# Mixing chain of a hybrid attention network stretched over nine steps, with the round loops unrolled

**Profile.** One profiled execution on the slowest core, in us unless ns is written; L12 is line 12 of the kernel. 1 busy time (PEld: TensorE's weight loads), 2 busy tenths in 40 slices (PEclk: granted clock), 3 DMA queues, 4 the chain that ended last, 5 costly groups with the idle time before them and its releaser, 6 DMA issues.

```text
span 283.5 us, 3728 instructions
## 1 busy us (share of the span) xinstructions
PE 253.6 (89%) x1160; PEld 194.9 (69%) x1176; DVE 176.0 (62%) x381; ACT 191.7 (68%) x291; POOL 197.6 (70%) x158
## 2 busy tenths in 40 slices
PE   6889599699988998959987799877999999999995
PEld 2568487477766886648766587656777777778773
DVE  3988768676483666455674545755556647664753
ACT  2298267978668646766667567675487975875971
POOL 2489723898758768676675867756787785986681
PEclk9999989999999999999999999999999999999999
DMA  7800000000000000000000000000001001000101
GB/s 219 366 0 3 0 1 0 2 0 0 0 1 2 0 0 0 2 1 0 0 0 0 0 0 0 0 0 0 0 2 38 0 2 37 0 0 0 39 0 37
DMA packets 5198, 5.35 MB, mean 19 GB/s; under 512 B 385, under 2 KB 4673, under 8 KB 4929
## 3 DMA queue, kind: packets, MB, share of 16 engines
q1 hardware_dynamic: 4672, 4.78, 5.0%
q10 hardware_dynamic: 512, 0.40, 0.5%
HBM read 4.14 MB, written 1.05 MB: 18 GB/s over the span
## 4 chain that ended last, share of the span: by engine, by line
PE 61%; ACT 16%; DVE 13%; issue 5%; DMA 2%; POOL 1%; another core or an unknown queue 1%; DVEq 0%; ACTq 0%; SPq 0%; POOLq 0%
PE ps L919 25%; PE ps L883 7%; PE ps L882 7%; PE ps L881 7%; ACT ah L483 4%; ACT act_buf L476 4%; PE ps L915 3%; ACT act_buf L469 3%; ACT r L459 2%; DVE side L671 2%; PE ps L796 2%; DVE side L678 2%; DMA xs<-in_x 2%; PE ps L956 2%; PE ps L819 2%
## 5 line engine op out<-in xcount | busy, mean ns | idle before, releaser
L335 POOL TENSOR_TENSOR al<-act_buf,ah 128x1024 fp32r<-128x1024 f32 x63 | 149.8, 2398 | 49.2 <-ACT ah L483 49.2
L469 ACT ACTIVATE act_buf<-ps,col_sb 128x512 f32<-128x512 f32 x64 | 43.3, 686 | 65.8 <-DVE side L678 32.4
L483 ACT CAST ah<-act_buf 128x1024 fp32r<-128x1024 f32 x63 | 66.2, 1051 | 2.6
L881 PE MATMUL ps<-xh,win_lo 128*128 128x512 f32 (+1 forms) x128 | 58.7, 459 | 7.0 <-ACT act_buf L469 7.0
L919 PE MATMUL ps<-ah,wout_lo 128*128 128x512 f32 x128 | 51.2, 400 | 0.0
L883 PE MATMUL ps<-xh,win_hi 128*128 128x512 f32 (+1 forms) x128 | 50.6, 395 | 0.0
L882 PE MATMUL ps<-xl,win_hi 128*128 128x512 f32 (+1 forms) x128 | 50.6, 395 | 0.0
L919 PE MATMUL ps<-ah,wout_hi 128*128 128x512 f32 x128 | 50.6, 395 | 0.0
L663 DVE TENSOR_SCALAR dec<-ps,col_sb 128x512 bf16<-128x512 f32 x32 | 23.9, 748 | 39.1 <-PE ps L883 39.1
L688 DVE SCALAR_TENSOR_TENSOR act_buf<-ps,col_sb,side 128x512 f32<-128x512 f32 x64 | 45.1, 747 | 3.1 <-DVE side L678 2.4
L919 PE MATMUL ps<-al,wout_hi 128*128 128x512 f32 x128 | 40.4, 396 | 0.0
(11 more groups left out here) (109 smaller groups left out, 302.4 us busy)
## 6 DMA issues: line engine op xcount, KB each, us to landing
xs<-in_x SPq DMA_DIRECT2D x4, 256.0 KB, 5.1
act_buf<-in_w_in SPq DMA_DIRECT2D x1, 1024.0 KB, 8.0
act_buf<-in_w_out SPq DMA_DIRECT2D x1, 1024.0 KB, 9.9
out_tokens<-xs SPq DMA_DIRECT2D x3, 256.0 KB, 2.3
bits<-in_bits_c SPq DMA_DIRECT2D x1, 576.0 KB, 10.8
sq_sb<-in_squares ACTq DMA_DIRECT2D x1, 256.0 KB, 5.2
out_tokens<-xs SPq DMA_DIRECT2D x2, 128.0 KB, 1.9
qk_sb<-in_q_k ACTq DMA_DIRECT2D x1, 64.0 KB, 3.5
```

The lines of the kernel that those rows point to most:

```text
L335: nc.gpsimd.tensor_tensor(al[:, a, :, :], act_buf[:, a, :, :], ah[:, a, :, :].bitcast(F32), ALU.subtract).then_inc(low_ready, 1)
L469: nc.scalar.activation(act_buf[:, t % ABUF, j, :], ps[j][:], ACT.Silu, bias=bias[:, 4 * q + j:4 * q + j + 1]).then_inc(inner_acts, 1)
L483: nc.scalar.copy(ah[:, a, :, :], act_buf[:, a, :, :]).then_inc(high_ready, 1)
L881: nc.tensor.matmul(bank, lo, rhi, start=start, stop=False)
```

**Timings so far.**

| | before |
|---|---|
| median of 3 runs | 285.18 us (285.17 to 285.24) |
| profiled execution, own time | 285.46 us |
| its span, first to last instruction | 283.5 us |
| TensorE matmul busy (PE) | 253.6 us, 89% |
| GpSimd (POOL) | 197.6 us, 70% |
| ScalarE (ACT) | 191.7 us, 68% |
| VectorE (DVE) | 176.0 us, 62% |
| mean granted TensorE clock | 0.994 |

**Computes.**

```python
x = x + attention(layernorm(x), Q, K, VO)          # softmax(q k / sqrt(128)) @ (x VO)
x = x + tree_net(layernorm(x), W_in, b_in, W_out)  # "the first net"
x = x + mixing(layernorm(x), W_write, W_read, decay, log_alpha)
x = x + tree_net(layernorm(x), W_in, b_in, W_out)  # "the second net", same weights

def tree_net(x):   # 8 trees of 255 nodes, depth 7
    logits = x @ W_in.T + b_in
    # one path through each tree: right where a node's logit is > 0
    return (silu(logits) * on_path) @ W_out.T

def mixing(x):     # linear attention with a decay, per sequence
    v = x @ W_write.T
    # reads[t] = sum over s < t of gamma**(t-1-s) * (x[t] . x_prev[s]) * v[s], x_prev: x one token earlier
    return exp(log_alpha) * (reads @ W_read.T)
```

**Change tried.** The mixing of a group now takes nine units instead of about four: in round i unit 1 has the statistics, unit 2 the normalisation to `r`, unit 3 the transposes of `r`; in round i + 1 unit 0 has scores and mask, unit 1 values, unit 2 the last product and the new residual, unit 3 the second normalisation; and in round i + 2 unit 0 the transposes of the second net's input, with its high and low part in units 0 and 1. On each engine such an operation stands at the end of the unit, behind the unit's own work. So rounds 5 and 6 carry part of the mixing, which they did not before. `mean_and_variance` becomes part of `statistics`, and the mixing's PSUM banks are dealt out anew. The loop over rounds 2 to 4 is unrolled on every engine.

Around the start of the first net, the second group's output product and the third group's gather are issued ahead of the transposes `a_back(0)` of the first net input; half of the last group's transposes moves into unit 0; exponentials, residuals and maxima are reordered; and GpSimd makes three mask steps behind the first net's normalised input, one behind the next group's shift and the last four in units 0, 2, 4 and 5 (units counted through), where all eight stood ahead of unit 0.

The diff, cut to its core; most removed lines, all of them in the listing above, are left out:

```diff
                                         ALU.mult).then_inc(a_shift, 1)
             a_norm(GROUPS)
-            for n in range(MASK_FIRST, BITS):
+            pool.wait_ge(ln1b_ready, TILES)
+            for n in range(MASK_FIRST):
                 mask_step(n)
-            pool.wait_ge(mask_steps, BITS)
-            nc.gpsimd.tensor_copy(mask[:, T:MW], mask[:, 0:MW - T]).then_inc(mask_ready, 1)
             a_norm(GROUPS + 1)
             a_shift_of(1)
+            mask_step(MASK_FIRST)
...
+            def unit(i, q):
+                n = UNITS * i + q
+                if q == 2 and mixes(i):
                     rsqrt(0, i)
...
+                if q == 3 and mixes(i - 1):
+                    rsqrt(1, i - 1)
+                if n in (1, 3):
+                    a_norm(GROUPS + 2 + n // 2)
+                    a_shift_of(2 + n // 2)
+                if q == 0 and mixes(i - 1):
+                    pool.wait_ge(r_ready, i - 1)
                     nc.gpsimd.tensor_tensor(xr[:], xm[:], r[:], ALU.add).then_inc(xr_ready, 1)
...
+                if q == 1 and mixes(i - 2):
+                    pool.wait_ge(xn_ready, i - 2)
+                    nc.gpsimd.tensor_copy(xs[:, (i - 3) * TILES:(i - 2) * TILES, :], xn[:]).then_inc(xs_ready, 1)
                 low(i, 2 * q)
...
+                if n < STEPS * ROUNDS // 2 - 1:
                     low(i, 2 * q + 1)
...
+                step = {0: 4, 2: 5, 4: 6, 5: 7}.get(n)
+                if step:
+                    mask_step(step)
+                if step == BITS - 1:
+                    pool.wait_ge(mask_steps, BITS)
+                    nc.gpsimd.tensor_copy(mask[:, T:MW], mask[:, 0:MW - T]).then_inc(mask_ready, 1)
+            for i in range(ROUNDS):
+                for q in range(UNITS):
+                    unit(i, q)
...
+                    a_exp(g, 0)
+                    if g == GROUPS - 1:
+                        a_high(0)
+                    a_exp(g, 1)
...
+                nc.scalar.copy(xh[:, GROUPS + i - 1, :], b1[:]).then_inc(xh_ready, 1)
+            def unit(i, q):
                 n = UNITS * i + q
...
                 silu_inner(i, q)
                 high(i, 2 * q, inner_acts, 2 * n + 2)
...
+                if n == STEPS * ROUNDS // 2 - 1:
                     last_leaf(n, 2 * q + 1)
                     return
                 silu_leaf(i, q)
...
                 high(i, 2 * q + 1, leaf_acts, n + 1)
...
+                if n == 0:
+                    a_gathered(GROUPS - 1)
+                if q == 0 and mixes(i - 2):
+                    net_high(i - 2)
+                if q == 0 and i:
+                    take_ffn(i)
+                if q == 1 and mixes(i - 1):
+                    act.wait_ge(zd_done, i - 1)
+                    nc.scalar.copy(zd[:], b2[:]).then_inc(zd_ready, 1)
+                if q == 2 and mixes(i):
                     normalise(0, r, xm, r_ready, i)
...
+                if q == 3 and mixes(i):
+                    act.wait_ge(rd_done, i)
+                    nc.scalar.copy(rd[:, :, 1:], b1[:].rearrange("p (b t) -> p b t", b=BPG)).then_inc(rd_ready, 1)
+                if q == 3 and mixes(i - 1):
                     normalise(1, ln2, xn, ln2_ready, i - 1)
...
+                if n in (0, 2, 4):
+                    a_normalise(1 + n // 2)
+                if n in (1, 3, 5):
+                    a_high(1 + n // 2)
+            for i in range(ROUNDS):
+                for q in range(UNITS):
+                    unit(i, q)
...
             def a_slot(slot):
...
                 if slot == 5:
...
+                    a_residual(0)
+                    a_stats_of_residual(0)
...
+                if slot == 5:
+                    a_normalise(GROUPS, 0, ln1b_ready)
+                if slot == 6:
+                    a_residual(1)
+                    a_low(0)
+                    a_stats_of_residual(1)
...
+                nc.vector.tensor_tensor(xl[:, GROUPS + i - 1, :], b1[:], xh[:, GROUPS + i - 1, :].bitcast(F32),
+                                        ALU.subtract).then_inc(ffn_in_ready, 1)
+            def unit(i, q):
+                n = UNITS * i + q
                 decide(i, q)
...
+                right_side(i, q)
+                left_side(i, q)
+                leaves(i, q)
+                if q == 0 and mixes(i - 1):
                     dve.wait_ge(mask_ready, 1)
                     for b, bank in enumerate((b2, b0)):
...
+                        dve.wait_ge(s_done, BPG * (i - 2) + b + 1)
                         nc.vector.tensor_tensor(pt[:, b, :], bank[:, 0:MW], mask[:], ALU.mult).then_inc(pt_ready, 1)
...
+                if q == 1 and mixes(i - 2):
+                    net_low(i - 2)
+                if q == 1 and mixes(i):
+                    wait(dve, xr_ready, i - 1)
+                    ffn_out(i, xm[:], xs[:, (i - 1) * TILES:i * TILES, :], xm_ready)
+                    statistics(0, xm, xm_ready, i)
+                if q == 1 and i > GROUPS:
+                    old = xs[:, (i - GROUPS - 1) * TILES:(i - GROUPS) * TILES, :]
+                    dve.wait_ge(xs_ready, i - GROUPS)
+                    ffn_out(i, old, old, final_ready)
+                if q == 2 and mixes(i - 1):
                     dve.wait_ge(mix_done, i - 1)
                     dve.wait_ge(xr_ready, i - 1)
...
+                    wait(dve, xs_ready, i - 2)
+                    nc.vector.tensor_tensor(xn[:], b1[:].rearrange("p (n d) -> p n d", d=D), xr[:],
                                             ALU.add).then_inc(xn_ready, 1)
                     statistics(1, xn, xn_ready, i - 1)
...
+                if n in (0, 2):
+                    a_residual(2 + n // 2)
+                if n in (1, 3):
+                    a_stats_of_residual(2 + n // 2)
+                if n in (2, 4, 6):
+                    a_low(n // 2)
...
                 a_slot(slot)
+            a_output(1)
+            a_gather(2)
+            a_back(0)
+            a_turn(GROUPS - 1, 0)
...
+            def mix_turn(i):
+                pe.wait_ge(r_ready, i)
+                pe.wait_ge(ffn_in_ready, 3)
+                wait(pe, xn_ready, i - 1)
+                transposes(b1, r, rd_done)
             def mix_scores(i):
                 pe.wait_ge(rd_ready, i)
...
+                pe.wait_ge(ffn_in_ready, GROUPS)
...
+                pe.wait_ge(rd_ready, min(i + 1, GROUPS))
+                transposes(b1, ln2, fd_done)
+            def unit(i, q):
+                n = UNITS * i + q
                 logits(i, q, 0)
                 logits(i, q, 1)
...
                 logits(i, q, 2)
...
+                if n == 0:
+                    a_turn(GROUPS - 1, 1)
                 penalise(i, q)
                 logits(i, q, 3)
...
+                if n == 0:
+                    a_output(2)
                     a_gather(3)
                     return
...
+                if n == 1:
+                    a_output(3)
+                if q == 0 and mixes(i - 1):
+                    mix_scores(i - 1)
+                if q == 1 and i:
+                    if i == 1:
+                        pe.wait_ge(ffn_in_ready, 2)
+                    if mixes(i - 1):
+                        pe.wait_ge(pt_ready, BPG * (i - 1))
+                    ffn_to_tokens(i)
+                if q == 1 and mixes(i - 1):
+                    mix_values(i - 1)
+                if q == 2 and mixes(i - 1):
+                    mix_out(i - 1)
+                if q == 3 and mixes(i):
+                    mix_turn(i)
+                if n == 3:
+                    a_back(2)
                 if q == 0:
...
+                    outputs(i - 1, 5)
+                    if mixes(i - 2):
+                        net_back(i - 2)
+                    outputs(i - 1, 6)
+                    outputs(i - 1, 7)
                     return
                 if q > 1:
                     outputs(i, 2 * q - 3)
...
                 outputs(i, 2 * q - 2)
...
+                if n in (1, 5):
+                    a_back(1 + n // 2)
```

More of the change, by code:

```diff
@@ L56, with mixes @@
 BITS = 8
-MASK_FIRST = 6
+MASK_FIRST = 3
 MW = T + P
+def mixes(group):
+    return 1 <= group <= GROUPS
 def hybrid_kernel(nc, x, q_k, squares, columns, w_in, w_out, penalty_c, bits_c, out):
@@ L304, in _ @@
             pool.wait_ge(bits_in, 16)
-            for n in range(MASK_FIRST):
-                mask_step(n)
             def a_shift_of(g):
@@ L336, in low @@
                                         ALU.subtract).then_inc(low_ready, 1)
-            def unit(i, q, post):
-                if post == "mix" and q == 1:
+            def unit(i, q):
+                n = UNITS * i + q
+                if q == 2 and mixes(i):
                     rsqrt(0, i)
[L341 to L346, removed]
+                if q == 3 and mixes(i - 1):
[5 more added lines that the diff above has]
+                    pool.wait_ge(r_ready, i - 1)
@@ L353, in unit @@
-                if not (isinstance(i, int) and i == ROUNDS - 1 and q == UNITS - 1):
+                if n < STEPS * ROUNDS // 2 - 1:
```

(153 more changed lines are left out.)

54 lines of the change are left out of this document (2 added, 52 removed).

**Forecast.** The prediction took TensorE's work to set the pace, with its idle time to be removed: 12.5 to 13 us from rounds 1 to 4 plus about 6 us at the start, summed as 19 us, to 266.5 us, from 261.5 to 272.

**Effect.** New time over old: 0.9244, so faster.

The kernel after takes 264.25 us (median of four runs, 262.74 to 264.74) against 285.21 us before: a ratio of 0.9244, 95% interval 0.9196 to 0.9293. The forecast was 266.5 us, from 261.5 to 272. The span fell by 20.8 us, from 283.5 to 262.7.

The account below looks back on a forecast made before the run.

Parts of the forecast that it names:

- That TensorE's work stays and its idle time goes: Mixing rounds: about 5 us of TensorE work per group stays; 15.2 us idle in rounds 1 to 4 yields 12.5 to 13.
- new stalls: Rounds 1 to 4: 2.5 us left for new short stalls where VectorE's statistics run up against the next decision.
- That the stretch gives each mixing step its time: Mixing chain: stretched over nine units, each mixing step has a whole unit for its latency; no separate size given.
- the wait of the scores for the copied transposes: Mixing: TensorE's scores wait 7.5 us for the copy of the transposed input, one of two names for the idle time.
- the wait of the logits for the SiLU: Mixing: second logits tile waits 7.0 us for the SiLU, held up by mixing operations ahead of it.
- The start: Before the mixing rounds: 2.5 + 2.9 us and a little from round 0's reordering, about 6 us gained.
- the wait for the normalised tiles: Start: transposes wait 4.7 us in three waits, longest 2.5; output product and gather fill it, 2.5 us counted.
- The decision in round 0 that held TensorE for 2.9 us: Start: the one decision held up behind a residual, 2.9 us, was to go.
- The rival that did not come: Late mixing step holds next decision or SiLU: 1 us in each of 24 units, gain lost, about 290 us; slower 0.03.
- The limits: Mixing rounds: GpSimd at 23.86 and ScalarE at 22.53 us stay below TensorE's 29.63, so neither should become the limit.

**Why the prediction was right in its time and wrong in two of its reasons.**

**The main cause.** The kernel became 21 us faster chiefly (about 11 us of it) because mixing operations no longer stand on VectorE between a unit's decision and its path sides. ScalarE's SiLU of a unit waits for the left side, TensorE's next logits wait for that SiLU, and every copy that ScalarE owes the mixing stands behind it. Two kernels show it alone: both with the chain over nine units and with TensorE's mixing operations in mid-unit, they differ only in VectorE's order. With VectorE's mixing operations ahead of the sides the kernel took 278.3 us, with them behind the unit's own work 265.2 us.

The combinations give the sizes, in the time of rounds 1 to 6: 182.7 us before; 182.3 with the loop unrolled (180.6 without the 1.6 us that a round at a granted clock of 0.95 cost it); 182.6 with the chain over nine units and the operations in mid-unit; 169.4 with the old units and the operations at the unit's end; 167.4 with both, the change itself. So, at the full clock, of 15.4 us the place at the end is worth about 11 us, the nine units 2 us more, and the unrolling about 2 us (0.7 us in each of three rounds), for which the prediction had no term.

**That TensorE's work stays and its idle time goes.** The prediction took 15.2 us of idle time in rounds 1 to 4, kept 2.5 us for new stalls and counted 12.5 to 13 us. The mechanism held, and the term was a little low: the rounds gave 15.4 us, about 2 us of them from the unrolling, and the new stalls came to 0.7 us (0.4 us for the normalised `r`, 0.3 us for a decision) instead of 2.5. Matmul busy time stayed at 253 us, 96% of the span now. By the Trainium skill, "Perfetto Trace Analysis", section "Identifying the Most-Contended Engine", that share is no good measure of the distance to the hardware's peak, because matmuls are pipelined, and the weight loads' share is one of the two to use instead; in this case's profiles it went from 69% to 74%. What the busy time does show here is that the waits are gone.

**That the stretch gives each mixing step its time.** The prediction named both the nine units and the place. It set the nine units, as time for each mixing step to land in, against the wait of the scores for the copied transposes (7.5 us), and the place against the wait of the logits for the SiLU (7.0 us). The first of these failed. With nine units and the operations in mid-unit, TensorE lost nearly as much at other steps: 6.4 us at the last product for its copied input and 4.8 us at the transposes for the normalised `r`. With the old units and the operations at the end, the scores' wait had left the list of long waits. The copy was late because ScalarE was late, and ScalarE was late because of VectorE's order: with that order alone changed, the wait of the last product for its copy fell from 6.4 to 0.7 us. The kernel after with unit 1's residual and statistics put back ahead of the sides, and TensorE's turn to tokens ahead of the penalty matmuls for their sake, took 269.5 us, against 264.25; with only TensorE's order put back it took 265.2 us.

**The start: 6 us forecast, 5.4 us found, for another reason.** The prediction let the output product and the gather fill the wait for the normalised tiles, 2.5 us. That term was too large. With the transposes issued ahead of them again, the kernel took 263.5 us; beside the only run of the kernel after with the same clock, of 262.7 us, the order is worth 0.5 to 0.9 us. In its place TensorE waits 1.06 us at the first logits, for the low part of their input.

From the first group's output products to the first logits, the kernel before took 39.70 - 25.17 = 14.5 us, the one with the order put back 35.60 - 24.94 = 10.7 us, the kernel after 36.87 - 26.93 = 9.9 us. So 3.9 of 4.6 us came with the other moves there. On TensorE these are three pieces: the wait for the tiles was 1.36 us instead of 2.50 + 0.48 (1.6 us less); the output products and the gather behind it ran at the full clock (1.7 us, as shown below); and half of the last group's transposes had moved into round 0 (0.4 us). The wait is shorter because VectorE is earlier with the tiles, and in the traces it is earlier because GpSimd's mask steps no longer run beside it (also below). No run changed the mask steps alone, so that cause is read and not tested.

The decision in round 0 that held TensorE for 2.9 us, behind a residual, has no entry in the list of waits after. Round 0, counted to the same work, became 2.5 us shorter and took on those 0.4 us of transposes, so that term was sized rightly. Against these gains, the first group's output products began 1.8 us later in the profiled run of the kernel after: between 5 and 15 us its granted clock was 0.66, where it was 1.00 before.

**The rival that did not come.** The prediction's way to a slower time was an operation at a unit's end that waits for a late mixing step and so holds the next decision, 1 us in each unit. In rounds 1 to 6 one decision came late, by 0.3 us. The 290 us given for it is the forecast of 266.5 plus 24; with the gain lost, as the prediction put it, the sum would be 285.2 + 24 = 309 us.

**The limits.** GpSimd and ScalarE stayed under TensorE's work in the mixing rounds, as said: 23.86 and 22.78 us in a round of 29.17. The chain of waits of the kernel after does run through GpSimd for 12% of the span, in rounds 0 and 1, where mask steps now stand between the low parts; TensorE has hardly an idle moment there.

**What to carry to other kernels.**

Where an in-order engine serves a steady loop and a slow side chain, first ask what the loop's next link on that engine is, and put the side chain's work behind it. Giving the side chain more steps of the loop to land in pays only after that. A wait that the profile names (a copy that came late) is to be followed back through the engine that owed it: its lateness here was made on VectorE, one engine before ScalarE that owed the copy.

**What the runs showed of the hardware beside it.**

Short pauses of TensorE cost more than their length here. In the kernel before, after its waits of 2.50 and 0.48 us for the normalised tiles, the matmuls from 34.46 us on ran at a granted clock of 0.62, that is, largely at 1.2 instead of 2.4 GHz:

```profile
28.66:33.05 4.39, 1.89 (x10) 1.34 (x9) 2.91 (x14) 0.89 (x2) 2.87 (x6) 1.00 0.00 0
34.46:38.90 4.44, 4.44 (x17) 3.93 (x18) 4.30 (x18) 3.91 (x11) 0.97 (x2) 0.62 0.00 0
```

The same eight output products took 1.86 us there and 1.05 us with the start rearranged, and the eight gather matmuls 2.79 against 1.89 us: 1.7 us in all. The Trainium skill, "TensorE: Matmul & The Clock Gate", section "What's actually happening", has two clock levels, set by how busy the array has recently been; the rows agree. The same page says that the moment of the change varies from run to run, and the times do as well: the kernel after took 262.74 us at a mean granted clock of 1.0 and 264.0 to 264.7 us at 0.987, the kernel before 285.1 us at 0.994 and 289.1 us at 0.976. In both the longer runs are those at the lower clock; what made the clock differ between runs of one kernel was not tested.

GpSimd and VectorE were slower beside each other at the start. On GpSimd before, a mask factor took 2.66 us while VectorE subtracted two operands in SBUF for 2.27 us (from 26.36 us), and 0.55 us at another time:

```profile
26.32 2.66 POOL L289 TENSOR_SCALAR factor<-bits,one,gpow 128x256 f32<-128x256 bf16 x1
...
32.37 0.55 POOL L289 TENSOR_SCALAR factor<-bits,one,gpow 128x256 f32<-128x256 bf16 x1
33.00 0.72 POOL L294 TENSOR_TENSOR mask<-mask,factor 128x256 f32<-128x256 f32 x1
```

VectorE's negated maxima, before, beside GpSimd's mask steps, and its four tiles, before, beside the last two of the rows above:

```profile
24.37 0.63 DVE L618 TENSOR_SCALAR nmx<-mx 128x2 f32<-128x2 f32 x1
25.63 0.72 DVE L618 TENSOR_SCALAR nmx<-mx 128x2 f32<-128x2 f32 x1
32.40 2.00 DVE L574 TENSOR_SCALAR lnt<-xs,mv,rstd 128x128 f32<-128x128 f32 x4 [1.41 <-POOL rstd L282]
```

The same after, with GpSimd idle:

```profile
26.14 0.17 DVE L602 TENSOR_SCALAR nmx<-mx 128x2 f32<-128x2 f32 x1
33.28 1.12 DVE L565 TENSOR_SCALAR lnt<-xs,mv,rstd 128x128 f32<-128x128 f32 x4
```

The Trainium skill, "SBUF — State Buffer", section "Who interferes with whom", has the two engines share a pair of ports, and a VectorE instruction with two SBUF inputs contend with a GpSimd instruction that reads SBUF. The mask factor's 2.66 us agrees with that.

The change makes GpSimd wait for the tiles before its first mask step. In the traces of the kernel after and of the four further kernels that share this order of GpSimd the tiles took 1.11 to 1.12 us, and in the kernel before 2.00 us. The two negated maxima account for 1.0 us (0.63 + 0.72 against 0.17 + 0.17) and the tiles for 0.9 us by which VectorE is earlier.
